# Routing logits, shared-expert jobs and combining moved to other places in a fused two-layer kernel

**Profiler page.** The page is one execution under the profiler, slowest core; times in us unless marked ns, Lnnn a source line. Parts: engine busy times, 40 slices in busy tenths (PEclk is TensorE's granted clock), DMA queues, the critical chain, the costliest instruction groups (busy, mean ns, idle before and its releaser), DMA issues. The chain is left out here.

```text
span 2458.5 us, 29679 instructions
## 1 busy us (share of the span) xinstructions
PE 1991.9 (81%) x8700; PEld 1129.6 (46%) x8700; DVE 1577.8 (64%) x3323; ACT 1177.7 (48%) x1863; POOL 1327.7 (54%) x1222
## 2 busy tenths in 40 slices
PE   6888878797879787669945887888879679999881
PEld 2333333333333333147832343534436456888771
DVE  1989988898989898934645655555654431322573
ACT  4574848483848474337721554454544311333320
POOL 1888888888879797937721222231131167000664
PEclk8998999899989999979977999999999889999996
DMA  4322221313040403010014343442342053444663
GB/s 184 113 105 82 85 104 58 129 39 149 36 152 36 152 34 145 1 71 26 9 48 73 67 81 69 71 88 55 64 76 37 23 219 129 143 135 137 189 202 107
DMA packets 91467, 228.78 MB, mean 93 GB/s; under 512 B 20192, under 2 KB 37232, under 8 KB 82736
## 3 DMA queue, kind: packets, MB, share of 16 engines
q1 hardware_dynamic: 73072, 188.71, 23.7%
q0 software_dynamic: 13824, 37.77, 6.8%
q10 hardware_dynamic: 4416, 0.53, 0.2%
HBM read 152.11 MB, written 69.99 MB: 90 GB/s over the span
## 5 line engine op out<-in xcount | busy, mean ns | idle before, releaser
L920 POOL TENSOR_TENSOR m_dbu<-m_u,m_bc 128x512 f32<-128x512 f32 x512 | 637.1, 1274 | 4.5 <-POOL m_u L914 3.4
L699 PE MATMUL P<-m_g,ident 128*128 128x512 f32 x1024 | 516.4, 638 | 142.8 <-DVE m_g L998 141.1
L826 ACT ACTIVATE P<-m_z,a_neg 128x512 f32<-128x512 f32 x512 | 336.3, 683 | 340.0 <-DVE m_g L998 187.3
L699 PEld LDWEIGHTS P<-m_g,ident 128*128 128x128 f32 x1024 | 189.2, 197 | 444.7 <-DVE m_g L998 256.9
L1803 ACT ACTIVATE a_pT<-P 128x512 f32<-128x512 f32 (+1 forms) x416 | 217.2, 562 | 216.3 <-PE P L1701 72.4
L998 DVE TENSOR_TENSOR m_g<-P,m_bc 128x512 f32<-128x512 f32 x384 | 258.3, 673 | 11.5 <-PE P L699 11.5
L989 DVE TENSOR_TENSOR_SCAN P<-P,m_dbu 128x512 f32<-128x512 f32 x192 | 228.7, 1218 | 42.0 <-ACT P L826 27.5
L989 DVE TENSOR_TENSOR_SCAN P<-P,m_state,m_dbu 128x512 f32<-128x512 f32 x192 | 239.7, 1280 | 20.8 <-POOL m_dbu L920 13.5
L900 POOL TENSOR_TENSOR m_g<-m_h,m_bc 128x512 f32<-128x512 f32 x128 | 164.2, 1283 | 109.4 <-PE P L699 57.2
L2388 POOL DMA_INDIRECT e_late<-e_ys,r_index x96 | 96.2, 1002 | 233.3 <-DMA e_ys<-e_y 205.1
L1675 PE MATMUL P<-a_ks,a_qs 96*128 96x512 bf16 (+3 forms) x384 | 132.2, 351 | 88.7 <-DVE a_mx L2018 26.7
(11 more groups left out here) (315 smaller groups left out, 3640.5 us busy)
## 6 DMA issues: line engine op xcount, KB each, us to landing
m_bc<-bc_scratch SPq DMA_DIRECT2D x64, 1024.0 KB, 6.8
e_xin<-e_xs SPq DMA_DIRECT2D x76, 256.0 KB, 2.9
e_ys<-e_y SPq DMA_DIRECT2D x76, 256.0 KB, 2.0
e_xs<-m_blank SPq DMA_DIRECT2D x8, 1600.0 KB, 13.9
a_scratch<-a_parts SPq DMA_DIRECT2D x16, 768.0 KB, 3.4
a_qs<-a_scratch SPq DMA_DIRECT2D x96, 128.0 KB, 5.1
a_ks<-a_scratch POOLq DMA_DIRECT2D x96, 128.0 KB, 5.0
e_wts<-in_e_w SPq DMA_DIRECT2D x16, 512.0 KB, 3.8
```

The costliest lines, as they stand in the source:

```text
L699: nc.tensor.matmul(P[:, Y[dt % 2], :], ident[:, :], g[:, r, :], start=(q == 0 and r == 0), stop=(q == 3 and r == 3)).then_inc(summed, 1)
L826: nc.scalar.activation(P[:, r, :], delta[half][:, dt, :], ACT.Exp, scale=a_neg[:, dt, q * 4 + r:q * 4 + r + 1]).then_inc(dA_ready, 1)
L920: nc.gpsimd.tensor_tensor(dbu[:, r, :], du[half][:, dt, :], bc[:, q * 4 + r, :], ALU.mult).then_inc(dbu_ready, 1)
```

**Timings so far.**

- time, median of 3: 2464.14 us (2462.76 to 2473.39)
- the profiled execution's own time: 2460.35 us
- its span: 2458.5 us
- mean granted TensorE clock: 0.923
- TensorE matmul busy: 1991.9 us (81%)
- VectorE busy: 1577.8 us (64%)
- GpSimd busy: 1327.7 us (54%)
- ScalarE busy: 1177.7 us (48%)

**Task.**

```python
# attention: 8 causal heads, 8 heads that see the last 64 tokens
x = layernorm(x + attention(x, Wq, Wk, Wv, Wo, bo))
# experts: one shared, 15 routed, three a token
shared = relu(xt @ sW1 + sb1) @ sW2 + sb2
probs = softmax(xt @ router_W + router_b)
top_p, top_i = top_k(probs, 3)            # cw: top_p at top_i, else 0
h = relu(einsum('nd,edh->neh', xt, eW1) + eb1)
ye = einsum('neh,ehd->ned', h, eW2) + eb2
x = layernorm(x + shared + einsum('ned,ne->nd', ye, cw))
```

**Modification.** It makes four moves, and the waits that belong to them.

- Attention's start: TensorE begins once the query and key weights are loaded, and waits for the constants only at its first value projection. The three memsets of ones in the key stacks go from VectorE's start to the ticks (-1, 17), (-1, 23) and (0, 1).
- Routing of part 0: the logits of token tiles 0 to 15, one block at tick 16 of the last sequence, become two side jobs at ticks 7 and 8; their softmax and choice of three follow at 15, those of tiles 16 to 23 at 20. The ranks move from tick 24 to 22, the places from 25 to 23. Eight token tiles instead of five are scattered within attention.
- The four shared jobs of the last sequence go behind all routed tiles and are added at once; the buffer that held them is gone.
- Part 0's tiles are combined one for each routed tile from the fourth tile of part 1 on (before, about four for three); the statistics follow each token tile, the normalisation of a chunk comes after the next chunk's first tile, and the last chunk's output leaves in two halves.

```diff
+def exponentials_act(nc, act, R, S, these):
+    R.exps_done = R.exps_done + 1
+    act.wait_ge(R.exp_wanted, R.exps_done)
+    nc.scalar.activation(S.expd[:, these, :], S.expd[:, these, :], ACT.Exp).then_inc(R.exp_ready, 1)
...
-    LOGITS_AT = {16: range(0, 16), 18: range(16, 20), 20: range(20, 24)}
-    SCATTER_AT = {4: (0, 3), 11: (3, 5)}
+    RAISE_AT = {(-1, 17): 0, (-1, 23): 1, (0, 1): 2}
+    SIDE_LOGITS_AT = {7: 0, 8: 1}
+    LOGITS_AT = {18: 16, 20: 20}
+    SCATTER_AT = {(NB - 1, 25): (0, 2), (NB, 0): (2, 3), (NB, 4): (3, 6), (NB, 10): (6, 8)}
...
+            sync.dma_start(wqk_sb[:, :, :], wqk).then_inc(first_loaded, 16)
             sync.wait_ge(const_pool, 1)
...
         def _(pe):
-            pe.wait_ge(loaded, 16 * 5)
-            pe.wait_ge(const_dve, 5)
-            pe.wait_ge(const_pool, 1)
-            pe.wait_ge(mask_ready, 3)
+            pe.wait_ge(first_loaded, 16)
...
+            def side_logits(g):
+                side_bank(SIDE_JOB["logits", g])
+                pe.wait_ge(R.loaded, 16 * 3)
+                logits_pe(nc, R, P[:, SIDE, 0:128], XT, range(8 * g, 8 * g + 8)).then_inc(side_ready, 1)
...
-            for i in range(RING):
-                last = nc.vector.memset(ks[i][ROWS:ROWS + 3, :, :], 1.0)
-            last.then_inc(const_dve, 1)
...
+            def raise_keys(i):
+                nc.vector.memset(ks[i][ROWS:ROWS + 3, :, :], 1.0).then_inc(keys_raised, 1)
+
+            def keep_logits(g):
+                dve.wait_ge(side_ready, SIDE_JOB["logits", g] + 1)
+                dve.wait_ge(R.loaded, 16 * 3)
+                steps.add_bias(P[:, SIDE, 0:128], slice(8 * g, 8 * g + 8))
+                nc.vector.memset(spare[:, 1:2], 0.0).then_inc(side_free, 1)
...
-    SENT_BEFORE = 5
+    SENT_BEFORE = 8
...
-    JOBS = [("shared", n) for n in range(SHARED)]
+    JOBS = [("shared", n) for n in range(OWN)]
     JOBS += [("routed", r) for r in range(ROUTED)]
+    JOBS += [("shared", n) for n in range(OWN, SHARED)]
     JOB_OF = {job: i for i, job in enumerate(JOBS)}
-    HELD_BEHIND = {FIRST_TILE[0] + 8 + n: OWN + n for n in range(SHARED - OWN)}
     COMBINE_BEHIND = {}
     for t in range(PART_TOKENS[0]):
-        COMBINE_BEHIND.setdefault(min(FIRST_TILE[1] + 6 // WIDE + 3 * t // (2 * WIDE), ROUTED - 1), []).append(t)
+        COMBINE_BEHIND.setdefault(min(FIRST_TILE[1] + 3 + t, ROUTED - 1), []).append(t)
...
+            send_out(NCH - 1, slice(0, 2))
+            send_out(NCH - 1, slice(2, 4))
...
             def combine(t):
+                c = t // 4
+                ln = lns_of[c % 2]
                 dve.wait_ge(gathered[t % RING], 48 * (t // RING + 1))
...
+                if t == FIRST_TOKENS[1]:
+                    dve.wait_ge(evicted, len(JOBS))
...
                 last.then_inc(combined, 1)
+                dve.wait_ge(combined, t + 1)
+                step(nc.vector.bn_stats(ln.stats[:, t % 4, :], ln.res[:, t % 4, :]))
                 if t % 4 == 3:
-                    dve.wait_ge(combined, t + 1)
-                    ln_dve(nc, dve, ln, lns, t // 4, stored[t // 4 % 2], 16, t // 8)
+                    ln_moments(nc, dve, ln, lns, step, steps_done)
+                if t % 4 == 0 and t:
+                    normalise(c - 1)
```

More of the change, by code:

```diff
@@ L99, in __init__ @@
         self.steps_done = 0
+        self.exps_wanted = 0
+        self.exps_done = 0
 class RoutingScratch:
-    def __init__(self, part, take, P, raw, rank, count, turned):
+    def __init__(self, part, take, P, rank, count, turned):
         n = PART_TOKENS[part]
@@ L136, in __init__, with logits_pe @@
         self.turned = [P[:, bank, at:at + width] for bank, at, width in turned]
[L139 to L143, removed]
+def logits_pe(nc, R, to, XT, tiles):
+    for n, t in enumerate(tiles):
         for k in range(2):
-            last = nc.tensor.matmul(S.raw[:, t, :], XT[:, k, here:here + 128], R.rw[:, k, :],
+            last = nc.tensor.matmul(to[:, n * 16:(n + 1) * 16], XT[:, k, t * 128:(t + 1) * 128], R.rw[:, k, :],
                                     start=(k == 0), stop=(k == 1))
-    if tiles[-1] == S.n - 1:
-        last.then_inc(R.logits_ready, 1)
+    return last
 def rank_pe(nc, pe, R, S):
@@ L229, in prepare, with add_bias @@
         dve.wait_ge(R.fresh, 7 * S.part + 7)
[L231 to L234, removed]
-        settle()
-        step(nc.vector.tensor_reduce(S.top, S.logits[:, :, 0:15], axis=AX.X, op=ALU.max))
+    def add_bias(self, raw, these):
+        n = these.stop - these.start
+        self.step(self.nc.vector.tensor_tensor(self.S.logits[:, these, :], raw.rearrange("p (t e) -> p t e", e=16),
+                                               self.R.rb[:, :].unsqueeze(1).to_broadcast([128, n, 16]), ALU.add))
+        self.settle()
@@ new lines, in softmax @@
+    def softmax(self, these):
+        nc, dve, R, S, step, settle = self.nc, self.dve, self.R, self.S, self.step, self.settle
+        n = these.stop - these.start
+        step(nc.vector.tensor_reduce(S.top[:, these], S.logits[:, these, 0:15], axis=AX.X, op=ALU.max))
+        settle()
+        nc.vector.tensor_tensor(S.expd[:, these, :], S.logits[:, these, 0:15], S.top[:, these].unsqueeze(2).to_broadcast([128, n, 15]),
+                                ALU.subtract).then_inc(R.exp_wanted, 1)
+        R.exps_wanted = R.exps_wanted + 1
+        dve.wait_ge(R.exp_ready, R.exps_wanted)
+        step(nc.vector.tensor_scalar(S.expd[:, these, :], S.expd[:, these, :], 1e-36, None, ALU.max))
@@ L237, in softmax @@
         settle()
[L238 to L241, removed]
+        step(nc.vector.tensor_reduce(S.total[:, these], S.expd[:, these, :], axis=AX.X, op=ALU.add))
         settle()
-        step(nc.vector.tensor_reduce(S.total, S.expd[:, :, :], axis=AX.X, op=ALU.add))
+        step(nc.vector.reciprocal(S.total[:, these], S.total[:, these]))
@@ L253, in choose_three @@
         nc.vector.memset(R.spare[:, 0:1], 0.0)
-        for t in range(S.n):
+        for t in range(these.start, these.stop):
             last = nc.vector.max(S.best[:, t, :], S.probs[:, t, 0:15])
@@ L257, in choose_three, with select @@
         settle()
-        step(nc.vector.tensor_copy(S.chosen[:, :, 0:3], S.best[:, :, 0:3]))
+        step(nc.vector.tensor_copy(S.chosen[:, these, 0:3], S.best[:, these, 0:3]))
         settle()
         nc.vector.memset(R.spare[:, 1:2], 0.0)
-        for t in range(S.n):
+        for t in range(these.start, these.stop):
             last = nc.vector.match_replace(S.rest[:, t, :], S.chosen[:, t, :], S.probs[:, t, :], 0.0)
         step(last)
-        settle()
+    def select(self):
+        nc, R, S = self.nc, self.R, self.S
+        self.settle()
         nc.vector.tensor_tensor(R.sel[:, self.here, 0:15], S.probs[:, :, 0:15], S.rest[:, :, 0:15],
@@ L1458, in attn_phase @@
         for kind, what in (("turn", turn_at(b, l)), ("qk", qk_at(b, l)), ("out", out_at(b, l)), ("v", v_at(b, l)),
-                           ("flip", flip_at(b, l))):
+                           ("flip", flip_at(b, l)), ("logits", logits_at(b, l))):
             if what is not None:
@@ L1503, in attn_phase @@
         mask_ready = sem("a_mask_ready")
+        keys_raised = sem("a_keys_raised")
+        first_loaded = sem("a_first_loaded")
         side_ready = sem("a_side_ready")
@@ L1546, in take @@
             return None
-        S = RoutingScratch(0, take, P, (MAXIMA, 0), (MAXIMA + 1, 0), (MAXIMA, 384), ((MAXIMA, 0, 512), (MAXIMA + 1, 0, 256)))
+        S = RoutingScratch(0, take, P, (MAXIMA + 1, 0), (MAXIMA, 384), ((MAXIMA, 0, 512), (MAXIMA + 1, 0, 256)))
         SCATTER_ORDER = [t for n in range(OWN) for t in pair(n)]
@@ L1553, in _ @@
         def _(sync):
+            sync.dma_start(wqk_sb[:, :, :], wqk).then_inc(first_loaded, 16)
             sync.wait_ge(const_pool, 1)
-            for dst, src in ((wqk_sb[:, :, :], wqk), (wv_sb[:, :, :], wv), (mask_in, masks), (wo_sb[:, :, :], wo),
+            for dst, src in ((wv_sb[:, :, :], wv), (mask_in, masks), (wo_sb[:, :, :], wo),
                              (bo_sb[:, :], bo.partition_broadcast(128))):
@@ L1643, in project_v @@
                 side_bank(SIDE_JOB["v", (b, j)])
+                if (b, j) == (0, 0):
+                    pe.wait_ge(loaded, 16 * 4)
+                    pe.wait_ge(const_dve, 5)
+                    pe.wait_ge(const_pool, 1)
+                    pe.wait_ge(mask_ready, 3)
                 for t in (2 * j, 2 * j + 1):
@@ L1693, in scores2 @@
                     pe.wait_ge(m_stacked, (Q + 1) * 48)
+                    if Q < RING:
+                        pe.wait_ge(keys_raised, Q + 1)
                 if unit >= 3:
@@ L1748, in values @@
                     last.then_inc(sum_ready, 1)
+            def side_logits(g):
+                side_bank(SIDE_JOB["logits", g])
+                pe.wait_ge(R.loaded, 16 * 3)
+                logits_pe(nc, R, P[:, SIDE, 0:128], XT, range(8 * g, 8 * g + 8)).then_inc(side_ready, 1)
             def logits(l):
-                if l == 16:
```

(89 more changed lines are left out.)

45 lines of the change are left out of this document (19 added, 26 removed).

**Estimate beforehand.** Bounds taken: TensorE, nearly always busy until the last expert tile, then GpSimd's late gathers; at attention's start, VectorE's memsets. Terms 16 + 4 + 2 - 1 = 21 us less gave 2443 us, range 2433 to 2457 in 8 of 10 cases.

**After the run.** Change in run time: -1.5%.

The changed kernel takes 2428.89 us (median of 4 runs, 2426.2 to 2433.02) against 2468.76 us of the kernel before on the same chip: a ratio of 0.9849, 95% interval 0.9824 to 0.9874. By that ratio it is about 37 us less, by the medians 40. The forecast was 21 us less.

What follows compares the result with a forecast made beforehand.

Steps and rivals of the forecast that it cites:

- Shared jobs behind all tiles: End of the expert stage: the last part's gathers run beside the last sequence's four shared jobs, giving 16 us back.
- the first tile: Start of the expert stage: first expert tile wanted 20 us earlier, behind 48 scatters ending near 2053 us; charged 1 us.
- The last gather: Tail behind TensorE: TensorE ends near 2408 us, last gather near 2426, then the same 16 us as before.
- way to the other side: Scatters delay GpSimd's last attention steps, logits starve ScalarE, each 10 us or more; combining delays late gathers: near 2470 us.
- The new pace of combining: Expert stage, combining one token tile per expert tile: no gain counted, named only as delaying the first late gathers.
- Attention's start: First projection evicted at about 1270 us instead of 1278.7; two memsets between maxima take some 4 back: 4 us gained.
- The logits and the routing: Routing of part 0 in attention: logits move without gain, a shorter routing chain on VectorE may give 2 us.
- The logits only move: Attention's last sequence: the logits, 12.4 us on TensorE in one block, change place, with no gain or cost counted.

**Why the prediction was right about the direction and too small in size.**

**What the time came from.** The main cause of the measured 37 us is the new way of combining, which the forecast had no gain for: one token tile an expert tile, instead of four for three, and the normalisation later. It is worth 20.6 us of the expert stage with the four shared jobs in their old place and 23.4 us with them in the new one. The second is the last sequence's four shared jobs behind all expert tiles, 11.9 or 14.7 us. The expert stage, in us:

| | shared jobs ahead of all tiles | shared jobs behind all tiles |
|---|---|---|
| old pace and place of the normalisation | 467.0 (the kernel before) | 455.1 |
| new pace and place | 446.4 | 431.7 (the changed kernel) |

The two kernels between keep the rest of the change. They took 2453.48 us (upper right) and 2451.34 us (lower left), against 2428.89 us of the changed kernel. With the old pace alone put back the stage took 448.9 us and the kernel 2448.96 us, with the normalisation's old place alone 436.0 and 2432.16 us, the latter no different from the changed kernel by the timing. Attention gives back 4.2 us.

**Shared jobs behind all tiles: 16 us forecast less 1 us for the first tile, 11.9 to 14.7 measured.** The idea held: the last part's gathers run beside the shared jobs, from 2381.0 us, 8.0 us ahead of TensorE's end. The sum came near, but two of its parts were off, and that they came near together is luck. With the new combining, the order shortens the part behind TensorE's last matmul by 19.6 us (58.1 to 38.5) and makes the part ahead of it 4.9 us longer (388.3 to 393.2 us from the last logits).

- The first tile was to cost 1 us. The 48 scatters ahead of it did end near the 2053 us of the forecast, at 2054.3, but the landing of the last one and the load of the tile's rows took until 2061.0, while TensorE was free at 2059.2. It waited 1.93 us, and its next groups ran slower (3.77 us for eight matmuls instead of 1.89): 4.9 us with that.
- The last gather was forecast 18 us behind TensorE's end and came 23.5 us behind it (2412.4 against 2388.9). The new combining holds the first late gathers up: they began 10.5 us behind the last expert tile's matmuls, where it was 3.9 us before. With the shared jobs in their old place this makes the tail 58.1 us, where it was 51.3. The prediction had named that, the combining "delays the first late gathers", as a way to the other side; it came true, at some 7 us.

**The new pace of combining: put at nothing in the sum, and this is the step that failed.** The prediction named "the combining, now one a tile up to the last" only as a way to lose time, and took TensorE's path up to 2408 us as full ("In the expert stage TensorE is nearly always busy, until the last expert tile"). It was not full. From 2314 to 2400 us TensorE of the kernel before stood for 18.4 us in seven waits (1.81, 4.81, 3.05, 2.67, 0.76, 4.21 and 1.07 us), and behind them ran partly at half its clock: eight matmuls took 3.75 us where they otherwise take 1.89. With the new combining and the shared jobs in their old place, the time from the last logits to TensorE's last matmul is 388.3 us instead of 415.7, 27.4 us less: the 18.4 us of waits and, for most of the rest, the slower matmuls. Neither this kernel nor the changed one has any wait of TensorE there.

The mechanism, read from the traces, has three links. GpSimd needs three gathers of 1.26 us and a quarter of an ln_rstd of 1.04 us, 4.0 us for a token tile. The old pace wanted four token tiles in three expert tiles of 3.89 us, that is one in 2.9 us; it outran the gathers, so that GpSimd was late with ln_rstd and VectorE waited 1.2 to 3.7 us for it in each chunk. The copy of the next expert's weights stands behind that wait in VectorE's order, so TensorE waited too. The new pace wants one in 3.89 us, which the gathers nearly keep: three of VectorE's waits for ln_rstd are 0.60, 1.67 and 2.72 us, so GpSimd still falls behind, but TensorE no longer waits (at the last of them no weights are left to copy). What the old pace costs is not the late ln_rstd alone. With only the pace put back VectorE waits 1.5 to 2.2 us for it and TensorE 3.1 to 4.7 us, since there VectorE also combines two token tiles ahead of one copy of weights. How the 17.2 us of the pace divide between the slow gathers and this doubled work was not tried. The Trainium skill, page "PSUM — Partial Sum Buffer", section "Engine vs sequencer instructions", says that "ScalarE/VectorE/GpSimdE queues are strict FIFO"; the trace agrees, the copy ready to run behind the wait of 3.38 us started 1.3 us after its end, when the four normalisations ahead of it were done.

The idle time could be read before the change: the chain of waits had "issue" pieces of 1.2 to 4.2 us inside the last expert tiles, and the last slices of TensorE ahead of its end were 8 and 8 behind four nines. "issue" meant there that TensorE waited for something that the profile didn't name, and it was the weights' copy.

**Attention's start: 4 us forecast, none in the traces.** The first query and key matmuls came at 1263.6 us instead of 1274.8, and the first scores 7.3 us sooner (1295.2 against 1302.5), so the first half of the step held. VectorE's timeline of the changed kernel, between maxima:

```profile
1310.45 0.29 DVE L2039 CUSTOM_DVE_ANT_0 P<-P,a_causal 128x128 f32<-128x128 f32 x1
...
1311.71 3.47 DVE L2097 MEMSET a_ks<- 3x4096 bf16 x1 [0.91 <-issue]
1315.21 0.69 DVE L2042 TENSOR_REDUCE a_mx<-P 128x1 f32<-128x512 f32 x1
```

One memset of 3.5 us costs 4.5 us between two maxima here, and TensorE waits 3.58 us for it; before, it cost VectorE 4.3 us each in a prologue, where TensorE waited too. After the first two memsets the first exponentials came 2.8 us sooner; at step 18 the lead was gone, and at step 80 (of 0 to 103) the two kernels were level. With the start alone put back, attention took 735.6 us, with the change 735.8; that kernel's median was 2438.54 us, but with three of its four runs at granted clocks of 0.915 to 0.917 against 0.921 to 0.925, so the timing alone leaves some us open. By the traces the term should have been zero: the lead was spent on the same memsets, now in a place where TensorE waits for VectorE.

**The logits and the routing: 2 us forecast as gain, none measured.** "The logits only move" was wrong as to their cost. Before, the block of 12.4 us made ScalarE wait once, 13.45 us, for scores. As two side jobs of 5.06 and 6.42 us they make it wait twice; ScalarE's timeline of the changed kernel:

```profile
1857.98 0.49 ACT L1828 ACTIVATE a_pT<-P 128x384 f32<-128x384 f32 x1 [8.25 <-PE P L1728]
...
1871.71 0.49 ACT L1828 ACTIVATE a_pT<-P 128x384 f32<-128x384 f32 x1 [10.96 <-PE P L1728]
```

Step 88's exponentials (of 0 to 103) start 15.3 us later than before (1871.7 against 1856.4). TensorE's mean granted clock from 1860 to 1880 us is 0.66, where it was 1.00. With the old ticks of the routing put back, the kernel took 2432.98 us, within the noise of the changed one; its last exponentials came 10.8 us sooner after attention's start (672.4 against 683.2 us), but attention's end only 0.7 us sooner. The scatters of the now eight token tiles then stand ahead of GpSimd's products for the last outputs. The last product starts at 699.6 us of attention in the changed kernel, at 698.1 with the old ticks and at 696.1 in the kernel before. So the side jobs cost little at attention's end only because something behind them, by the trace the scatters, takes nearly as much; this part is argued from the trace, not tried. The strongest way to the other side that the prediction named did happen in both its halves, scatters ahead of GpSimd's last steps and side jobs starving ScalarE, but not "each by 10 us or more" at the end: together 4.2 us of attention.

**The sum.** Forecast 16 + 4 + 2 - 1 = 21 us; measured in the traces 14.7 for the order with its first tile, 20.6 for the combining (35.3 - 14.7) and -4.2 for attention, start and routing together: 31.1 us between these two spans, 37 us by the ratio of all runs. The difference of 6 us between the two is not explained by stages; the profiled run of the kernel before, 2460.35 us, was faster than its median. The time, 2428.89 us, lies 4 us under the lower end of the range of 2433 to 2457 us.

**What to carry to other kernels.**

Work interleaved into a pipeline should not be asked for faster than its slowest supplier gives it, nor in pairs behind one step: compare the pace of the interleaving with the period of the engine that feeds it (here 2.9 us a token tile against 4.0 us of gathers), since a wait in an in-order engine holds up everything behind it, the main path's operands too. Look for the stages where the "full" engine isn't, by windows of 30 us rather than by its share of the span; the shortfall of 8 us in one window of 30 was part of the 27 us that TensorE gained here. Independent tail work goes beside the slow gathers of the last part, not ahead of everything; and work moved out of a prologue is free only if its new place is idle.

**What the runs showed of the hardware.**

A short stall could cost TensorE more than its length: after the 4.81 us wait the next eight matmuls took 3.75 us instead of 1.89, with a mean granted clock of 0.89 in that window of 30 us against 1.00 without the stalls. Not every stall did: behind waits of 1.81 and 2.67 us the same group took 1.97 us. And the time of one and the same kernel goes with the mean granted clock of its execution: the kernel with the old start took 2427.96, 2436.55, 2440.54 and 2443.09 us at 0.925, 0.917, 0.917 and 0.915. Differences of a few us between kernels are better read by stages of a trace than by medians of four runs.
